# First tile's maxima in the streaming block, keys1 cleared during tile 0, V's scaling shared out anew

## The chip, the cores and the metric

One core of one Trainium2 chip. The metric is the time of one execution in microseconds on the device, the median of several runs. The engines are TensorE (PE), VectorE (DVE), ScalarE (ACT), GpSimd (POOL) and SyncE (SP), which here only issues DMAs. Each engine runs its own instructions in order, and they wait for one another through semaphores.

## The reference

The kernel computes two gated cross-attention layers on x (8 x 56 rows of 256) and a context (8 x 1500 rows of 256). The first layer takes nearly all the time:

```
q = (x @ Wq + bq) / 4;  k, v = (ctx @ Wkv + bkv)     # 16 heads of 16
q = fq_sym(q, per row and head); k = fq_sym(k, per row and head); v = fq_sym(v, per column over all keys)
attn = softmax(q k^T)            # 448 queries x 12000 keys per head: all batches attend to all keys
attn = fq_unsigned(attn, per row)                    # 0..255 times max/255
out  = (attn @ v) @ Wp + bp
```

`fq_sym(t)` is `round(t/s)*s` with `s = max|t|/127`. A quantised feed-forward layer, a second cross-attention over the raw context and an fp8 gated feed-forward layer follow. The mask hides nothing.

## The kernel before, in words

**Streaming block (lines 264 to 671).** The context comes in 24 chunks of 500 rows (CH, NCH). PE transposes a chunk and projects it on K and V. DVE takes the largest magnitude of every key row and head and rounds (`project`), PE turns the keys back, and ACT, DVE and POOL split the rounded keys in three bf16 parts: k1 (ACT, L464), the remainder r1 (DVE, `remainder`, L580), k2 (ACT, L466), k3 (POOL, L501). ACT's queue stores the three parts to DRAM (`store_keys`, L456); there are two buffers of each part, so chunk n's k1 waits until the stores of chunk n-2 have landed. V goes to `v_f32`; POOL adds its bias (L506), and DVE keeps column maxima (`chunk_max`, L594, with `fold`, L585).

After the last chunk DVE reduces the maxima to `vm` (L644), PE turns `vm`, DVE makes the scales (L653 to L656) and PE spreads them over all rows (L422). Then V, 96 column blocks (`v_f32[:, 0:96, :]`), is multiplied by 127/max and rounded. `V_PARTS` gives DVE four parts of 16 blocks that it writes as int16 (L265), which ACT converts to bf16 (L492). `V_POOL_PARTS` gives POOL two parts of 16 blocks that it scales in place (L265), which DVE rounds by adding and subtracting 1.5*2^23 (L670). Meanwhile SP, once all key parts are stored, loads the keys of head pair 0 into `keys[0]` in 30 slices (L185, `load_keys`).

**Attention block (lines 728 to 986).** 56 tiles (NT) of 128 query rows: 8 head pairs of 7 tiles (TPP). Each tile passes over 24 chunks of 500 keys twice: PE makes scores into `m_ps` (three banks) for the row maximum (`max_scores`, L848; DVE `largest`, L944, then `tile_max` and `bias`), and again into `x_ps` (four banks) for the exponential (`scores`, L856; ACT `weights`, L924, two chunks at a time). The maxima run 30 chunks (one tile and LEAD = 6) ahead of the exponentials. PE's order is written out: for two chunks the scores, then two chunks of maxima of the next tile, then the product with V (`weigh`, L868) of the chunk 20 back.

A unit is four chunks, six units to a tile (NU). ACT writes a unit of `probs` as bytes, SP transposes it by DMA into `words` (L784), POOL casts it to bf16 in two instructions (`unpack`, L828), and PE weighs it. There are three slots of each (RING): ACT's unit u waits until unit u-3 is transposed, SP's until unit u-3 is cast, POOL's until unit u-3 is weighed. The weighing of tile 0 begins at its chunk 22.

At the block's start SP issues 13 loads of the later layers' weights (L765 to L776), then goes round the units: transpose, then one slice of the keys of the next pair (L790) while there are slices left. `keys[0]` and `keys[1]` take turns by pair; the unused rows of each must be zero, which POOL writes at the block's start for `keys[1]` (L801) and SP waits for before its first unit. DVE starts with the 24 maxima of tile 0, the six of tile 1, and a mask pass over the fp8 weights (L970); POOL works on these weights after the units of tiles 1 to 40, one slice a tile (`weights_to_fp8`).

Of the kernel before, what the change touches and what calls it, by code (L numbers as in the profile page):

```python
# [20 lines left out]
ALLK = B * KEYS  # L21
# [74 lines left out]

V_PARTS = [(0, 16), (16, 32), (32, 48), (48, 64)]
V_POOL_PARTS = [(64, 80), (80, NKT)]
ROUND = 1.5 * 2.0 ** 23
# [29 lines left out]
def build(nc, x, ctx, g_xattn, g_ffn, Wq, bq, Wkv, bkv, Wp, bp, ffn_k, ffn_b,  # L129
# [9 lines left out]
    with ExitStack() as whole:  # L139
        def tensor(scope, name, shape, dt):  # L140
            return scope.enter_context(nc.sbuf_tensor(name, shape, dt))

        def psum(scope, name, shape, dt):
            return scope.enter_context(nc.psum_tensor(name, shape, dt))
# [27 lines left out]
        qT_stored, sq_stored, sq_loaded, sqr_ready, sq_ready = (sem(whole, n) for n in names)  # L172
        sq_rows = tensor(whole, "sq_rows", [NT, 128], F32)

        def load_chunk(sp, n):
# [13 lines left out]
        with ExitStack() as c:  # L189
# [34 lines left out]
            vmax = tensor(c, "vmax", [KT, VM_SLOTS, D], F32)  # L224
            vm = tensor(c, "vm", [KT, D], F32)
            vb = tensor(c, "vb", [128, 2, 2, 128], F32)
# [7 lines left out]
            def stage(n, dt):  # L234
# [12 lines left out]
            kv_ps = psum(c, "kv_ps", [128, 4, 512], F32)  # L247
            kT_ps = psum(c, "kT_ps", [128, 2, 512], F32)
            q_ps = kT_ps[0:RT, :, :].rearrange("p a b -> p (a b)")
            qT_ps = kT_ps[:, 1, 0:ROWS].bitcast(BF16).rearrange("p (h r) -> p h r", h=2)  # L250
# [5 lines left out]
             kT_ready, k1_ready, r1_ready, k2_ready, k3_ready, steps2, v_projected, v_biased, vmax_done) = (sem(c, n) for n in names)  # L256
            vc = tensor(c, "vc", [128, 3, 2], F32)
            names = ("vmax_ready", "vmT_ready", "vb_ready", "bc_ready", "steps2b", "rsv_ready", "v_rounded", "v_scaled", "v_converted",
                     "bias_steps", "bias_ready")
# [61 lines left out]
            def _(pe):  # L321
# [101 lines left out]
                m.then_inc(bc_ready, 1)  # L423

            @block.scalar
            def _(act):
# [61 lines left out]

                for i, (lo, hi) in enumerate(V_PARTS):
                    act.wait_ge(v_rounded, i + 1)  # L490
                    v = v_int[0:KT, lo * D:hi * D]
                    nc.scalar.activation(v, v.bitcast(I16), ACT.Copy).then_inc(v_converted, 1)  # L492

            @block.gpsimd
# [45 lines left out]
            def _(dve):  # L540
# [82 lines left out]
                def body(n, b, first=False, last=False):  # L623
                    if n == 0:
                        normalise_rows()
                    if n == 1:
                        quantise_queries()
                    if not first:
                        dve.wait_ge(kd_ready, n)
                    project(n, b)  # L630
                    if n == 1:
                        scales_out()
                    if n >= 2:
                        chunk_max(n - 2)
                    if not first:
                        remainder(n - 1, 1 - b)

                for n in range(NCH):
                    body(n, n % 2, first=n == 0)
# [4 lines left out]
                nc.vector.tensor_reduce(vm[:, :], vmax[:, 0:VM_SLOTS // 4, :].rearrange("p t d -> p d t"), AX_X, ALU.max).then_inc(vmax_ready, 1)  # L644
                remainder(NCH - 1, 1)

# [18 lines left out]
                for lo, hi in V_PARTS:  # L665
                    scale_values(nc.vector, v_int[0:KT, lo * D:hi * D].bitcast(I16).rearrange("p (t d) -> p t d", d=D), lo, hi,
                                 kv_ps[0:KT, 1, 0:D]).then_inc(v_rounded, 1)
                for i, (lo, hi) in enumerate(V_POOL_PARTS):
                    dve.wait_ge(v_scaled, i + 1)
                    nc.vector.tensor_scalar(v_int3[0:KT, lo:hi, :], v_f32[:, lo:hi, :], ROUND, ROUND, ALU.add, ALU.subtract) \  # L670
                        .then_inc(v_converted, 1)
# [51 lines left out]
        with ExitStack() as c:  # L723
# [4 lines left out]
            probsT = tensor(c, "probsT", [128, RING, 2, UB, 128], BF16)  # L728
            mx = tensor(c, "mx", [128, TPP, NCH], F32)
            m_tile = tensor(c, "m_tile", [128, NT], F32)  # L730
            nbias = tensor(c, "nbias", [128, NT], F32)
# [3 lines left out]
            names = ("scores_ready", "probs_ready", "mscores_ready",  # L735
                     "max_ready", "max_done", "bias_ready", "unpacked", "av_done", "o_copied",
                     "w8_loaded", "w8_power", "w8_steps")
            (scores_ready, probs_ready, mscores_ready,
             max_ready, max_done, bias_ready, unpacked, av_done, o_copied,
             w8_loaded, w8_power, w8_steps) = (sem(c, n) for n in names)  # L740
            flipped = [sem(c, f"flipped{j}") for j in range(RING)]
# [21 lines left out]
            def _(sp):  # L763
# [11 lines left out]
                sp.dma_start(bp_bc, bp.partition_broadcast(RT)).then_inc(fb_loaded, 16)  # L775
                sp.dma_start(wp, Wp.rearrange("(c p) n -> p c n", p=128)).then_inc(fb_loaded, 16)  # L776
                def body(n, pair, t):
                    if isinstance(n, int) and t == TPP - 1 and pair >= 1:
                        store_heads(sp, pair - 1)
                    for u in range(NU):  # L780
                        sp.wait_ge(probs_ready, EXPS * n + exps_through(UC * u + UC - 1))
                        if n * NU + u >= RING:
                            sp.wait_ge(unpacked, NU * n + u - RING + 1)
                        sp.dma_start_transpose(words[:, u % RING, :, :],  # L784
                                               probs[:, u % RING * UB:(u % RING + 1) * UB, :].rearrange("p t k -> p (t k)").bitcast(I16)) \
                            .then_inc(flipped[u % RING], 16)
# [7 lines left out]
                sp.wait_ge(pads_zero, 3 + KEY_PARTS)  # L794
                for n in range(NT):
# [3 lines left out]
            def _(pool):  # L799
                nc.gpsimd.memset(probs[:, :, BLK:BLK_PAD], 0).then_inc(pads_zero, 1)  # L800
                nc.gpsimd.memset(keys[1][:, :].bitcast(F32), 0.0).then_inc(pads_zero, 1)  # L801

# [27 lines left out]

                pool.wait_ge(pads_zero, 3 + KEY_PARTS)
# [72 lines left out]
            def _(act):  # L904
# [8 lines left out]
                def weights(n, ks):  # L913
# [4 lines left out]
                    if k == 0:  # L918
                        act.wait_ge(bias_ready, n + 1)
                    if k % UC == 0:  # L920
# [15 lines left out]
            def _(dve):  # L936
# [15 lines left out]
                def bias(n, pair=0):  # L952

                    dve.wait_ge(max_done, n + 1)
                    nc.vector.tensor_scalar(nbias[:, bass.ds(n, 1)], m_tile[:, bass.ds(n, 1)], sq_neg[:, bass.ds(n, 1)], LN255,
                                            ALU.mult, ALU.add).then_inc(bias_ready, 1)

# [615 lines left out]
```

## Time and profile before

| | |
|---|---|
| median of 3 runs | 1278.23 us (1277.74 to 1278.89) |
| profiled execution | 1279.67 us, span 1277.9 us |
| busy in the span | PE 91%, DVE 88%, ACT 74%, POOL 70% |
| streaming block | to about 286 us |
| attention block | 286 to about 1127 us |
| mean granted clock of TensorE | 0.962 of full |

The page shows busy time by engine and by slice of the span, the DMA queues, and the costliest groups of instructions. Further views list instructions in order of time, who waited for whom, and busy time, granted clock and DMA share of any stretch. Times are microseconds from the span's start; the line numbers are those of the kernel before.

### The profile page before, as it was taken

How to read it: one execution, taken by the hardware profiler on the slowest of the kernel's cores; microseconds unless marked ns; L12 is line 12 of the kernel's file. 1: busy time of each engine (PE TensorE's matmuls, PEld its weight loads, DVE VectorE, ACT ScalarE, POOL GpSimd, SP SyncE). 2: the span in 40 equal slices, each digit the busy share in tenths (PEclk: the TensorE clock that was granted, in tenths of full speed). 3: DMA queues.
4: the chain of work that ended last, by engine and by line, in shares of the span. 5: the costliest groups of instructions: out<-in, count | busy, mean ns of one | idle time of the engine just before them, and what ended most of it. 6: DMA issues, size and time to landing. Idle time of an engine off the chain costs nothing. (4 is left out here: it accounts for less than half of the span.)

```text
span 1277.9 us, 30924 instructions
## 1 busy us (share of the span) xinstructions
PE 1163.6 (91%) x10066; PEld 699.7 (55%) x10066; DVE 1120.4 (88%) x1974; ACT 943.1 (74%) x1527; POOL 895.0 (70%) x803
## 2 busy tenths in 40 slices
PE   5999999619999999999999999999999999868985
PEld 4888888502555555555555555555555555444552
DVE  3778888889999999999999999999999999564446
ACT  2344444343999999999999999999999999921113
POOL 1255545562899999999999889999988888830100
PEclk9999999855999999999999999999999999989997
DMA  4355555456776766766776776677777765679830
GB/s 154 120 190 205 191 202 187 132 122 185 135 140 113 140 138 123 139 143 128 134 140 130 129 142 138 124 142 141 120 141 142 119 113 107 120 198 279 246 73 15
DMA packets 418881, 184.65 MB, mean 144 GB/s; under 512 B 376291, under 2 KB 406011, under 8 KB 418792
## 3 DMA queue, kind: packets, MB, share of 16 engines
q1 hardware_dynamic: 394950, 151.66, 55.3%
q10 hardware_dynamic: 20386, 19.59, 4.6%
q0 software_dynamic: 3456, 12.29, 3.9%
q8 instruction: 46, 0.75, 0.2%
q14 instruction: 43, 0.35, 0.1%
HBM read 63.04 MB, written 32.35 MB: 75 GB/s over the span
## 5 line engine op out<-in xcount | busy, mean ns | idle before, releaser
L944 DVE TENSOR_REDUCE mx<-m_ps 128x500 f32 (+1 forms) x1344 | 800.9, 687 | 5.0 <-PE m_ps L848 4.8
L924 ACT ACTIVATE probs<-x_ps,nbias,sq_tile 128x1000 uint8<-128x1000 f32 x672 | 786.0, 1197 | 25.5 <-PE x_ps L856 13.9
L828 POOL CAST probsT<-words 125x1024 bf16<-125x1024 uint8 x672 | 673.7, 1041 | 92.7 <-PE o_ps L868 47.6
L848 PE MATMUL m_ps<-keys,q_stat 128*128 128x500 bf16 x1344 | 489.1, 382 | 30.3 <-PEq L673 23.3
L856 PE MATMUL x_ps<-keys,q_stat 128*128 128x500 bf16 x1344 | 400.3, 379 | 17.9 <-ACT probs L924 11.2
L868 PEld LDWEIGHTS o_ps<-v_int,probsT 125*128 125x128 bf16 x5376 | 294.0, 96 | 199.2 <-POOL probsT L828 5.1
L868 PE MATMUL o_ps<-v_int,probsT 125*128 125x32 bf16 x5376 | 321.1, 177 | 4.7 <-POOL probsT L828 4.6
L848 PEld LDWEIGHTS m_ps<-keys,q_stat 128*128 (+1 forms) x1344 | 130.4, 97 | 175.6 <-DVE mx L944 85.7
L391 PE MATMUL kv_ps<-wkv,v_int 128*125 128x256 f32 x768 | 181.8, 380 | 0.0
L391 PEld LDWEIGHTS kv_ps<-wkv,v_int 128*125 128x125 f32 x768 | 135.6, 189 | 23.2 <-issue 0.2
L924 ACT ACTIVATION_READ_ACCUMULATOR probs<-x_ps,nbias,sq_tile (+1 forms) x672 | 142.7, 212 | 0.0
L501 POOL TENSOR_TENSOR v_int<-v_int 128x1000 bf16<-128x1000 f32 x24 | 53.8, 2241 | 102.3 <-DVE v_int L574 89.8
L856 PEld LDWEIGHTS x_ps<-keys,q_stat 128*128 (+1 forms) x1344 | 80.4, 97 | 56.5 <-ACT probs L924 31.8
L506 POOL TENSOR_TENSOR v_f<-v_f,bkv_bc 125x1024 f32<-125x1024 f32 x24 | 56.5, 2357 | 38.6 <-DVE v_int L574 38.6
L443 ACT ACTIVATE v_f<-kv_ps 125x1024 f32 (+1 forms) x24 | 24.6, 1025 | 58.5 <-PE kv_ps L391 58.5
L466 ACT ACTIVATE v_int<-v_int 128x1000 bf16<-128x1000 f32 x24 | 24.9, 1037 | 53.1 <-DVE v_int L580 53.1
L564 DVE TENSOR_REDUCE ks<-kv_ps 125x64 f32<-125x1024 f32 x24 | 29.4, 1224 | 33.8 <-issue 18.9
L594 DVE TENSOR_REDUCE vmax<-v_f 125x256 f32<-125x1024 f32 x24 | 46.8, 1949 | 2.1 <-POOL v_f L506 2.0
L328 PE MATMUL cT_ps<-identf,v_int 125*128 125x125 f32 x192 | 26.2, 282 | 15.7 <-DMA v_int<-in_ctx 15.7
L1343 ACT ACTIVATE p<-bank,bst 120x500 f32<-120x500 f32 (+1 forms) x16 | 9.1, 583 | 41.9 <-DVE bst L1262 41.9
L433 ACT ACTIVATE v_int<-cT_ps 128x1000 f32<-128x1000 f32 x24 | 24.1, 1004 | 21.2 <-issue 19.3
L1110 POOL DMA_DIRECT2D v_int<-in_ctx x12 | 6.4, 544 | 40.9 <-PE bank L1470 33.6
(228 smaller groups left out, 801.0 us busy)
## 6 DMA issues: line engine op xcount, KB each, us to landing
kT_split<-v_int ACTq DMA_DIRECT2D x72, 250.0 KB, 3.2
keys<-kT_split SPq DMA_DIRECT2D x240, 75.0 KB, 2.6
v_int<-in_ctx SPq DMA_DIRECT2D x24, 500.0 KB
ctxT<-v_int SPq DMA_DIRECT2D x24, 500.0 KB, 4.3
v_int<-ctxT SPq DMA_DIRECT2D x4, 1500.0 KB, 8.0
keys<-ctxT SPq DMA_DIRECT2D x4, 1500.0 KB, 16.0
v_int<-in_ctx POOLq DMA_DIRECT2D x12, 500.0 KB, 12.9
words<-probs SPq DMA_TRANSPOSE x336, 3.3
```

What stands on the lines that cost most here:

```text
L328: m = pe.transpose(xT_ps[:, h, j * KT:(j + 1) * KT], ctx_in[b][:, j, h * 128:(h + 1) * 128], identf[0:KT, 0:KT])
L391: m = pe.matmul(kv_ps[0:KT, 2 * part + j // 2, (j % 2) * D:(j % 2 + 1) * D], ctxT[b][:, h, j * KT:(j + 1) * KT], wkv[:, h, part * D:(part ...
L501: nc.gpsimd.tensor_tensor(k3[b], r1[b], k2[b], ALU.subtract).then_inc(k3_ready, 1)
L506: nc.gpsimd.tensor_tensor(v, v, bkv_bc[:, D:2 * D].unsqueeze(1).to_broadcast([KT, KPC, D]), ALU.add) \
L564: nc.vector.tensor_reduce(ks[:, 0, :], projected, AX_X, ALU.max, apply_absolute_value=True).then_inc(steps2, 1)
L594: nc.vector.tensor_reduce(vmax[:, at:at + 1, :], v_f32[:, n * KPC:(n + 1) * KPC, :].rearrange("p t d -> p d t"), AX_X, ALU.max, apply_abso ...
L828: m = nc.gpsimd.tensor_copy(probsT[0:KT, u % RING, r, :, :], pairs[:, :, :, r])
L848: pe.matmul(m_ps[:, k % MB, 0:CH], q_flat[:, bass.ds(n * 128, 128)], keys[pair % 2][:, k * CH:(k + 1) * CH], start=True, stop=True).then_i ...
L856: m = pe.matmul(x_ps[:, k % XB, 0:CH], q_flat[:, bass.ds(n * 128, 128)], keys[pair % 2][:, k * CH:(k + 1) * CH], start=True, stop=True)
L868: m = pe.matmul(o_ps[:, 0:PP], probsT[0:KT, u % RING, i % 2, k % UC * KPC // 2 + i // 2, :], v_int3[0:KT, k * KPC + i, pair * PP:(pair + 1 ...
L924: nc.scalar.activation(probs[:, at:at + len(ks) * CH // BLK, 0:BLK].rearrange("p (a b) c -> p a b c", a=len(ks)), x_ps[:, k % XB:k % XB + ...
L944: nc.vector.tensor_reduce(mx[:, bass.ds(in_pair(n, pair), 1), k], m_ps[:, k % MB, 0:CH], AX_X, ALU.max).then_inc(max_ready, 1)
```

## The change

- The tensors `mx`, `m_tile`, `nbias` and four semaphores live for the whole kernel. The 24 maxima of tile 0, its maximum and its bias move to the end of the streaming block: PE makes the scores in three free PSUM banks once all slices of pair 0 are in, DVE reduces them behind its parts of V.
- DVE scales three parts of V, POOL three. ACT rounds two of POOL's parts in two passes, DVE the third. ACT runs one small exponential ahead of its conversions.
- In the last step of the loop the remainder of chunk 22 stands ahead of a maximum, and the remainder of chunk 23, before at the end, ahead of the last two.
- `keys[1]` is cleared in six pieces, each behind the casts of one unit of tile 0. SP no longer waits for it before its first unit but before the first slice of pair 1. These slices start with tile 1, two a unit for six units, then one.
- The mask pass goes to tile 5, the fp8 slices to tiles 7 to 46.
- The slices of pair 0 stand behind the last key stores, as before.

```diff
-V_PARTS = [(0, 16), (16, 32), (32, 48), (48, 64)]
-V_POOL_PARTS = [(64, 80), (80, NKT)]
+V_PARTS = [(0, 16), (16, 32), (32, 48)]
+V_POOL_PARTS = [(48, 64), (64, 80), (80, NKT)]
+V_ACT_ROUNDS = 2
...
+            first_scores = [kv_ps[:, 2, 0:CH], kv_ps[:, 3, 0:CH], kT_ps[:, 1, 0:CH]]
...
+                pe.wait_ge(v_projected, NCH)
+                pe.wait_ge(sq_ready, 1)
+                pe.wait_ge(q_loaded, 96)
+                pe.wait_ge(first_keys_loaded, 16 * KSLICES)
+                for k in range(NCH):
+                    if k >= MB:
+                        pe.wait_ge(max_ready, k - MB + 1)
+                    pe.matmul(first_scores[k % MB], q_stat[:, 0, 0:128], keys[0][:, k * CH:(k + 1) * CH], start=True, stop=True) \
+                        .then_inc(mscores_ready, 1)
...
+                def round_scaled(i):
+                    lo, hi = V_POOL_PARTS[i]
+                    act.wait_ge(v_scaled, i + 1)
+                    nc.scalar.activation(v_f32[:, lo:hi, :], v_f32[:, lo:hi, :], ACT.Copy, bias=ROUND).then_inc(v_shifted, 1)
+                    act.wait_ge(v_shifted, i + 1)
+                    nc.scalar.activation(v_int3[0:KT, lo:hi, :], v_f32[:, lo:hi, :], ACT.Copy, bias=-ROUND).then_inc(v_converted, 1)
+
+                act.wait_ge(sq_ready, 1)
+                nc.scalar.activation(exp_once[:, :], sq_tile[:, 0:1], ACT.Exp, scale=0.0)
+                convert(0)
+                convert(1)
+                round_scaled(0)
+                convert(2)
+                round_scaled(1)
...
                     project(n, b)
...
+                    if last:
+                        remainder(n - 1, 1 - b)
                     if n >= 2:
                         chunk_max(n - 2)
                     if not first:
-                        remainder(n - 1, 1 - b)
+                        remainder(n if last else n - 1, b if last else 1 - b)
...
-                remainder(NCH - 1, 1)
...
-                for i, (lo, hi) in enumerate(V_POOL_PARTS):
+                for k in range(NCH):
+                    dve.wait_ge(mscores_ready, k + 1)
+                    nc.vector.tensor_reduce(mx[:, 0:1, k], first_scores[k % MB], AX_X, ALU.max).then_inc(max_ready, 1)
...
+                for i, (lo, hi) in list(enumerate(V_POOL_PARTS))[V_ACT_ROUNDS:]:
...
+                def key_slices(pair, unit):
+
+                    if pair == 0 and unit < NU:
+                        return []
+                    if pair == 0 and unit < 2 * NU:
+                        return [2 * (unit - NU), 2 * (unit - NU) + 1]
+                    return [unit] if unit < KSLICES else []
...
-                        if pair < PAIRS - 1 and t * NU + u < KSLICES:
-                            if t == 0 and u == 0:
+                        slices = key_slices(pair, t * NU + u)
+                        if pair < PAIRS - 1 and slices:
+                            if slices[0] == 0:
                                 sp.wait_ge(scores_ready, EXPS * n + 1)
-                            load_keys(sp, pair + 1, [t * NU + u])
+                                sp.wait_ge(pads_zero, 2 + KEY_PARTS + NU)
+                            load_keys(sp, pair + 1, slices)
...
-                nc.gpsimd.memset(keys[1][:, :].bitcast(F32), 0.0).then_inc(pads_zero, 1)
...
                         unpack(n, u)
-                    if 1 <= n <= 5 * SLICES:
-                        weights_to_fp8(n - 1)
+                        if n == 0:
+                            part = slice(u * ALLK // NU, (u + 1) * ALLK // NU)
+                            nc.gpsimd.memset(keys[1][:, part].bitcast(F32), 0.0).then_inc(pads_zero, 1)
+                    if TPP <= n < TPP + 5 * SLICES:
+                        weights_to_fp8(n - TPP)
...
-                for k in range(NCH + LEAD):
+                for k in range(NCH, NCH + LEAD):
                     max_scores(*ahead(0, k, 0), 0)
...
-                for k in range(NCH):
-                    largest(0, k)
-                tile_max(0)
-                bias(0)
                 for k in range(LEAD):
                     largest(1, k)
-
-                dve.wait_ge(w8_loaded, 48)
-                nc.vector.tensor_scalar(w8[:, :].bitcast(I16), upper_halves(w8_in[:, :]), 0x7F80, None, ALU.bitwise_and) \
-                    .then_inc(w8_power, 1)
...
+                        if isinstance(n, int) and n == TPP - 2 and k == 2:
+                            dve.wait_ge(w8_loaded, 48)
+                            nc.vector.tensor_scalar(w8[:, :].bitcast(I16), upper_halves(w8_in[:, :]), 0x7F80, None, ALU.bitwise_and) \
+                                .then_inc(w8_power, 1)
```

## Rows read from the trace of the kernel before

**Rows 1.** Waits from 320 to 1110 us: total us, times, longest

```profile
ACT probs L924 <- DMA words<-probs: 8.7, 18, 1.0
...
DVE mx L944 <- PE m_ps L848: 2.7, 8, 0.8
```

**Rows 2.** The page's groups: busy us, mean ns, then idle before

```profile
L924 ACT ACTIVATE probs<-x_ps,nbias,sq_tile 128x1000 uint8<-128x1000 f32 x672 | 786.0, 1197 | 25.5 <-PE x_ps L856 13.9
```

**Rows 3.** Timeline of DVE, 251 to 302 us: start, duration, line, operation

```profile
251.38 1.91 DVE L594 TENSOR_REDUCE vmax<-v_f 125x256 f32<-125x1024 f32 x1 [0.38 <-POOL v_f L506]
...
255.92 1.19 DVE L580 TENSOR_TENSOR v_int<-kT_ps,v_int 128x1000 f32<-128x1000 f32 x1
...
258.68 1.68 DVE L654 TENSOR_SCALAR vc<-vc 128x2 f32<-128x2 f32 x1
...
260.59 0.43 DVE L656 COPY vb<-vc 128x512 f32<-128x512 f32 x1
...
264.20 17.41 DVE L265 TENSOR_TENSOR v_int<-v_f,kv_ps 125x4096 int16<-125x4096 f32 x4 [0.20 <-DMA kT_split<-v_int]
...
287.11 14.14 DVE L944 TENSOR_REDUCE mx<-m_ps 128x1 f32<-128x500 f32 x24 [1.09 <-PE m_ps L848]
```

**Rows 4.** Timeline of SP: first slice of pair 0, first and last of 13 loads

```profile
264.15 14.18 SPq L185 DMA_DIRECT2D keys<-kT_split  x30
...
286.31 0.90 SPq L765 DMA_DIRECT2D w_in<-in_L_ffn_w_gating  x2
...
296.94 0.43 SPq L776 DMA_DIRECT2D wkv<-in_L_xattn_Wp  x1
```

**Rows 5.** Timeline of DVE at the start of the regular attention

```profile
301.63 3.60 DVE L944 TENSOR_REDUCE mx<-m_ps 128x1 f32<-128x500 f32 x6
305.14 3.35 DVE L970 TENSOR_SCALAR w<-w_in 128x6144 int16<-128x6144 int16 x1
```

**Rows 6.** Timeline of ACT: the first two exponentials

```profile
305.00 1.19 ACT L924 ACTIVATE probs<-x_ps,nbias,sq_tile 128x1000 uint8<-128x1000 f32 x1 [1.92 <-PE x_ps L856]
...
306.66 1.19 ACT L924 ACTIVATE probs<-x_ps,nbias,sq_tile 128x1000 uint8<-128x1000 f32 x1 [0.39 <-PE x_ps L856]
```

**Rows 7.** Timeline of ACT and its queue, 247 to 272 us

```profile
247.54 3.11 ACTq L456 DMA_DIRECT2D kT_split<-v_int  x3
253.48 1.00 ACT L464 ACTIVATE v_int<-kT_ps 128x1000 bf16<-128x1000 f32 x1 [4.91 <-POOL v_int L501]
...
268.66 3.62 ACT L492 ACTIVATE v_int<-v_int 125x4096 bf16<-125x4096 int16 x1 [10.48 <-DVE v_int L265]
```

**Rows 8.** Timeline of POOL, 258 to 292 us

```profile
258.26 2.07 POOL L501 TENSOR_TENSOR v_int<-v_int 128x1000 bf16<-128x1000 f32 x1 [4.87 <-ACT v_int L466]
263.75 17.68 POOL L265 TENSOR_TENSOR v_f<-v_f,rsv_bc 125x4096 f32<-125x4096 f32 x2 [3.42 <-DVE rsv_bc L659]
...
286.46 5.10 POOL L801 MEMSET keys<- 128x6000 f32 x1
```

**Rows 9.** Stretches of 1 us: busy per engine, clock, DMA share, GB/s

```profile
279.00:280.00 1.00, 0.00 (x0) 0.00 (x0) 1.00 (x1) 1.00 (x1) 1.00 (x1) 0.50 0.55 82
...
301.00:302.00 1.00, 0.91 (x2) 0.10 (x1) 0.93 (x4) 0.21 (x1) 0.00 (x0) 0.50 0.40 130
```

**Rows 10.** Timeline of POOL in tile 0: the casts of one unit

```profile
323.04 2.02 POOL L828 CAST probsT<-words 125x1024 bf16<-125x1024 uint8 x2 [0.87 <-PE o_ps L868]
```

**Rows 11.** All transposes (L784): from issue to landing

```profile
DMA to landing us min/median/max: 3.0/3.3/5.4
```

**Rows 12.** Stretches of 0.5 us, columns as in rows 9 (PE first, then PEld)

```profile
243.50:244.00 0.50, 0.25 (x3) 0.02 (x1) 0.50 (x1) 0.46 (x1) 0.00 (x0) 1.00 0.00 0
...
246.50:247.00 0.50, 0.00 (x0) 0.00 (x0) 0.50 (x1) 0.00 (x0) 0.50 (x2) 0.78 0.00 0
...
309.00:309.50 0.50, 0.36 (x1) 0.13 (x2) 0.50 (x2) 0.00 (x0) 0.00 (x0) 0.50 0.34 72
...
315.00:315.50 0.50, 0.50 (x4) 0.27 (x3) 0.50 (x2) 0.30 (x3) 0.00 (x0) 0.95 1.09 214
```

More of the change, by code:

```diff
@@ L173, in build @@
         sq_rows = tensor(whole, "sq_rows", [NT, 128], F32)
+        mx = tensor(whole, "mx", [128, TPP, NCH], F32)
+        m_tile = tensor(whole, "m_tile", [128, NT], F32)
+        nbias = tensor(whole, "nbias", [128, NT], F32)
+        names = ("mscores_ready", "max_ready", "max_done", "row_bias_ready")
+        mscores_ready, max_ready, max_done, row_bias_ready = (sem(whole, n) for n in names)
         def load_chunk(sp, n):
@@ L224, in build @@
             vmax = tensor(c, "vmax", [KT, VM_SLOTS, D], F32)
-            vm = tensor(c, "vm", [KT, D], F32)
+            vm = vmax[:, VM_SLOTS // 4, :]
             vb = tensor(c, "vb", [128, 2, 2, 128], F32)
@@ L257, in build @@
             vc = tensor(c, "vc", [128, 3, 2], F32)
+            exp_once = tensor(c, "exp_once", [128, 1], F32)
+            v_shifted = sem(c, "v_shifted")
             names = ("vmax_ready", "vmT_ready", "vb_ready", "bc_ready", "steps2b", "rsv_ready", "v_rounded", "v_scaled", "v_converted",
@@ L487, in _, with convert @@
                     store_keys(NCH - 2 + b, b)
-                for i, (lo, hi) in enumerate(V_PARTS):
+                def convert(i):
+                    lo, hi = V_PARTS[i]
                     act.wait_ge(v_rounded, i + 1)
@@ L635, in body @@
                     if not first:
-                        remainder(n - 1, 1 - b)
+                        remainder(n if last else n - 1, b if last else 1 - b)
                 for n in range(NCH):
-                    body(n, n % 2, first=n == 0)
+                    body(n, n % 2, first=n == 0, last=n == NCH - 1)
                 chunk_max(NCH - 2)
@@ L643, in _ @@
                 fold(VM_SLOTS // 2)
-                nc.vector.tensor_reduce(vm[:, :], vmax[:, 0:VM_SLOTS // 4, :].rearrange("p t d -> p d t"), AX_X, ALU.max).then_inc(vmax_ready, 1)
-                remainder(NCH - 1, 1)
+                nc.vector.tensor_reduce(vm, vmax[:, 0:VM_SLOTS // 4, :].rearrange("p t d -> p d t"), AX_X, ALU.max).then_inc(vmax_ready, 1)
                 step = Steps(dve, steps2b)
@@ L667, in _ @@
                                  kv_ps[0:KT, 1, 0:D]).then_inc(v_rounded, 1)
-                for i, (lo, hi) in enumerate(V_POOL_PARTS):
+                for k in range(NCH):
+                    dve.wait_ge(mscores_ready, k + 1)
+                    nc.vector.tensor_reduce(mx[:, 0:1, k], first_scores[k % MB], AX_X, ALU.max).then_inc(max_ready, 1)
+                dve.wait_ge(max_ready, NCH)
+                nc.vector.tensor_reduce(m_tile[:, 0:1], mx[:, 0:1, :], AX_X, ALU.max).then_inc(max_done, 1)
+                dve.wait_ge(max_done, 1)
+                nc.vector.tensor_scalar(nbias[:, 0:1], m_tile[:, 0:1], sq_neg[:, 0:1], LN255, ALU.mult, ALU.add).then_inc(row_bias_ready, 1)
+                for i, (lo, hi) in list(enumerate(V_POOL_PARTS))[V_ACT_ROUNDS:]:
                     dve.wait_ge(v_scaled, i + 1)
@@ L728, in build @@
             probsT = tensor(c, "probsT", [128, RING, 2, UB, 128], BF16)
-            mx = tensor(c, "mx", [128, TPP, NCH], F32)
-            m_tile = tensor(c, "m_tile", [128, NT], F32)
-            nbias = tensor(c, "nbias", [128, NT], F32)
             x_ps = psum(c, "x_ps", [128, XB, 512], F32)
@@ L734, in build @@
             o_ps = psum(c, "o_ps", [128, 512], F32)
[L735 to L740, printed above, removed]
+            names = ("scores_ready", "probs_ready", "unpacked", "av_done", "o_copied", "w8_loaded", "w8_power", "w8_steps")
+            scores_ready, probs_ready, unpacked, av_done, o_copied, w8_loaded, w8_power, w8_steps = (sem(c, n) for n in names)
             flipped = [sem(c, f"flipped{j}") for j in range(RING)]
@@ L786, in body @@
                             .then_inc(flipped[u % RING], 16)
-                        if pair < PAIRS - 1 and t * NU + u < KSLICES:
-                            if t == 0 and u == 0:
+                        slices = key_slices(pair, t * NU + u)
+                        if pair < PAIRS - 1 and slices:
+                            if slices[0] == 0:
                                 sp.wait_ge(scores_ready, EXPS * n + 1)
-                            load_keys(sp, pair + 1, [t * NU + u])
+                                sp.wait_ge(pads_zero, 2 + KEY_PARTS + NU)
+                            load_keys(sp, pair + 1, slices)
                     if isinstance(n, int) and t == TPP - 1 and pair >= 1:
                         regroup_heads(sp, pair - 1)
-                sp.wait_ge(pads_zero, 3 + KEY_PARTS)
+                sp.wait_ge(pads_zero, 2 + KEY_PARTS)
                 for n in range(NT):
@@ L829, in unpack @@
                     m.then_inc(unpacked, 1)
-                pool.wait_ge(pads_zero, 3 + KEY_PARTS)
                 for n in range(NT):
@@ L918, in weights @@
                     if k == 0:
-                        act.wait_ge(bias_ready, n + 1)
+                        act.wait_ge(row_bias_ready, n + 1)
                     if k % UC == 0:
@@ L955, in bias @@
                     nc.vector.tensor_scalar(nbias[:, bass.ds(n, 1)], m_tile[:, bass.ds(n, 1)], sq_neg[:, bass.ds(n, 1)], LN255,
-                                            ALU.mult, ALU.add).then_inc(bias_ready, 1)
+                                            ALU.mult, ALU.add).then_inc(row_bias_ready, 1)
                 def copy_out(n):
```

## The prediction

> **What bounds the kernel now.** I read the busy shares over time first (VectorE nine tenths or more from 300 us to the end of the attention), then the waits of that stretch, then the timeline from 243 to 320 us, where the change works. Inside the attention VectorE is the bound: in 790 us it waited 2.7 us for TensorE, 0.8 at the longest, while ScalarE waited 8.7 us for transposed probabilities, 1.0 at the longest [rows 1]. So a stall of ScalarE of 1.0 comes through to VectorE as 0.8, and time is won or lost there only as VectorE's stream starts earlier, does less, or idles. One exponential (two chunks) takes 786.0/672 = 1.17 us at full clock [rows 2].
>
> Ahead of the attention the reader is to see one chain: VectorE scales V from 264.20 to 281.61 [rows 3], rounds two parts, the block changes at 286.31 [rows 4], 24 maxima of tile 0 run from 287.11 to 301.25 [rows 3], six maxima of tile 1 from 301.63, then the 3.35 us mask pass of the fp8 weights to 308.49 [rows 5], and only there begins the regular body. The first exponential starts at 305.00 [rows 6].
>
> **The change, part by part.** (1) The end of the streaming block. The remainder of chunk 23 now stands ahead of the maxima of chunks 22 and 23. It needs ScalarE's copy of chunk 23, which stood at 253.48 because its buffer was still being stored by the DMAs issued at 247.54 [rows 7]. The remainder of chunk 22 moves up too, past a 1.9 us maximum, so those stores go out a little earlier (I take 0.8; bounds 0 and 1.9). VectorE then waits for the copy until about 253.7, where before it worked, and runs 1.2 (remainder) + 1.95 (chunk 22) + 4.6 (251.38 to the end of the reduction at 256.0: chunk 23, folds, reduction) = 261.45 for V's column maxima, 5.4 late [rows 3]. Something comes back: the tiny scale step at 258.68 took 1.68 us, as long as GpSimd's subtraction (258.26 to 260.33) ran beside it; that subtraction is now over before [rows 3, 8]. Maxima to that step: 1.6 before (257.11 to 258.68), taken as 1.3 without the transpose of the query scales; the step and the reciprocal 0.4; from the copy at 260.59 to the scaling 3.6, less a 0.2 wait. So V's scaling starts at 261.45 + 1.3 + 0.4 + 3.4 = 266.5 instead of 264.20 (bounds 264.5 and 267.5).
>
> The key stores gain: remainder to subtraction 2.3, subtraction 2.07, to the first key slice 3.8 [rows 3, 4, 8]; from 253.7 that gives 261.9 instead of 264.15. The 30 slices moved for 15.4 us (to about 279.55) [rows 4, 9], so they are in at 277.3.
>
> (2) The tail. VectorE scales three parts, not four: 3 x 4.35 = 13.05 to 279.6 [rows 3]. The keys are there, so the 24 maxima take their old 14.2 to 293.8, tile maximum and bias 0.4, one rounding part at most 2.35 (281.61 to 286.31 held two and the exit): 296.5. GpSimd's three parts of 8.84 [rows 8] end at 292.9, before VectorE needs them. ScalarE is last: its first conversion starts 4.46 after V's scaling, each pass is 3.62 [rows 7], the second can't start before 275.3, and two conversions, two passes, one conversion, two passes stand in a row: 275.3 + 6 x 3.68 = 297.4. The block changes at 297.65, 11.3 later than before.
>
> (3) The start of the attention. From the change of block the first maximum took 0.8, six maxima 3.6, and the first exponential came 3.37 after the first of the six [rows 3 to 6]. Now: exponentials from 297.65 + 4.2 = 301.85, the body from 302.05. Against 308.49 VectorE is **6.4 ahead**. The half-clock phase (1.66 us from one exponential to the next [rows 6]) is met either way; its VectorE idle is left even. The preloaded exponential table is worth nothing: before it loaded at 301.8 while the scores were not yet there.
>
> (4) The mask pass goes to tile 5, where VectorE has no idle time: **+3.35** [rows 5]. GpSimd casts there almost without pause, a cast is 1.01 [rows 10], and the tiny step of part 1 shows VectorE held until GpSimd's instruction ends; between 0 and 1.0 I take **+0.5**. The Trainium skill (SBUF — State Buffer, Who interferes with whom) gives this a reason: VectorE's faster modes and GpSimd need the same pair of ports, and whoever starts first keeps it for the whole instruction. By that rule the pass costs 3.35 to 4.4 and stops GpSimd meanwhile; without it 3.35.
>
> (5) First stall. SP's 13 weight loads still stand at the head of its queue: issued from 286.31 to 297.37, 11.1 us [rows 4], moving until about 301.4, 15.1 after the block's start [rows 9]. Before, 14 us of maxima covered them; that cover is gone. Now the first transpose is wanted at 301.85 + 1.7 + 1.2 = 304.75 but SP reaches it at 308.75, with the loads in front until 312.75. A transpose lands 3.3 after its issue at the median [rows 11]. Bounds for this one: 312.1 (nothing in front counts) and 316.0 (3.3 after the drain); the loads were visibly still moving 4 us after the last was issued, so I take 2.1 behind the drain, 314.85, since a part of the 3.3 is its own issue. ScalarE may run three units (six exponentials) ahead of the transposes. Its seventh would start at 301.85 + 8.6 = 310.45 (six steps between 1.17 and 1.66). Stall 4.4, of which VectorE sees **4.1** (1.4 to 5). 
> (6) Second stall. keys1's clearing, 5.10 us in the shade of the maxima before [rows 8], is six pieces of 0.85, each behind the casts of one unit of tile 0 (2.02 [rows 10]). From 314.85 the six units take 6 x 2.87 = 17.2: cleared at 332.05. SP waits for that behind its seventh transpose, and its eighth stands behind this wait and two slices (0.6 each): issued at 333.3, landed at 336.6 (338.7 with the longest landing, 5.4). ScalarE's 21st exponential needs it and would start at 314.85 + 14 x 1.17 = 331.2. Stall 5.4, VectorE **5.1** (3.5, if the first stall doesn't happen, to 7.2). Were GpSimd not late here, weighing would be next: it needs the sixth unit's casts at about 330.
>
> (7) Fp8 slices of GpSimd, six tiles later, and the slices of keys of pair 1: the same instructions behind the same covers. All idle time of VectorE after 320 us is 2.7 [rows 1], so they move the time by less than that either way; I take 0.
>
> Sum: -6.4 + 3.35 + 0.5 + 4.1 + 5.1 = **+6.6**. TensorE's clock comes on top: the granted clock fell 3.05 us after the last matmul (243.75 to 246.8) and rose 5.9 after they ran densely again (309.14 to 315.0) [rows 12]. In both stalls TensorE idles some 4.6 and 5.4 us, longer than that. A fall in the first is paid out of the second stall, which counts from the transpose. In the second it costs 5 us of steps at up to twice 1.17, 2.4 at most; I take 1.2. Together +7.8. The working stands on the profiled run (1279.67, span 1277.9), 0.1% above the median of 1278.23; on the median it gives **1286.0**.
>
> **Rivals.** A: the weights don't hold the transpose; the first stall is 1.4: +3.9 + 1.2, 1283.3. For it: no row shows a transpose held by loads; against it: its start 4 us ahead of their end. B: the clearing is done in time for SP, only the first stall remains: -6.4 + 3.85 + 4.1 = +1.5, **1279.7**. It needs the eighth transpose landed before 331.2; against it stand 17.2 us of casts and clearing in one queue. C, the other side: the ring of three units hides both delays, since ScalarE needs nothing of the late transposes until its seventh and 21st exponential. It decides if the first transpose lands 12.8 after the block's start and the eighth before 331.2; price 0 instead of 9.2: -2.6, and -4.6 if V's scaling starts at 264.5. About **1275**. D: the clock falls in the second stall and again in the pause of the mask pass in tile 5 (TensorE idle for some 3 us, about what the fall took): +6.6 + 2 x 2.4, and a landing of 5.4: **1291**.
>
> **How the numbers follow.** Forecast 0.60, A 0.12, B 0.10, C 0.10, D 0.08. A run tells a difference from none at about 0.2%, 2.6 us. Faster: most of C, 0.08. Same: B with the rest of C and the low ends of A and the forecast, 0.12. Slower: 0.80. The likeliest case alone spans 1281 to 1291; to leave no more than 2 in 10 out the range goes down to B: 1278 to 1291.
>
> **What would show it.** The block change near 297.6 with ScalarE's second rounding pass as its last work; a wait of VectorE of some 5 us ahead of chunk 23's remainder; the first exponential near 301.9; ScalarE waiting over 3 us for transposes ahead of the seventh and the 21st exponential; SP's eighth transpose only after the sixth clearing piece; the mask pass in tile 5 with 3.3 us or more. Wrong I would be if the first transpose lands within 13 us of the block's start, or if the eighth is issued before the sixth clearing piece ends.

## The result, and the profile after

The changed kernel takes 1288.55 us (median of 6 runs, 1287.22 to 1292.54); the kernel before, in its runs of the same comparison, 1278.49 (6 runs, 1277.46 to 1279.48). The ratio is 1.0083 with an interval of 1.0067 to 1.0098: **10 us slower**, where 7.8 were forecast and 1286.0 stood on record. The profiled execution took 1287.47, its span is 1285.7.

Timeline of VectorE at the end of the streaming block and the start of the attention (start us, duration, line, operation, and in brackets the idle time before and who ended it); it answers to [rows 3, 5].

```profile
253.98 1.20 DVE L616 TENSOR_TENSOR v_int<-kT_ps,v_int 128x1000 f32<-128x1000 f32 x1 [4.84 <-ACT v_int L483]
...
262.75 0.17 DVE L691 TENSOR_SCALAR vc<-vc 128x2 f32<-128x2 f32 x1
...
266.48 13.07 DVE L274 TENSOR_TENSOR v_int<-v_f,kv_ps 125x4096 int16<-125x4096 f32 x3
...
297.78 3.61 DVE L992 TENSOR_REDUCE mx<-m_ps 128x1 f32<-128x500 f32 x6 [1.19 <-PE m_ps L896]
...
316.98 1.26 DVE L992 TENSOR_REDUCE mx<-m_ps 128x1 f32<-128x500 f32 x2 [5.44 <-PE m_ps L896]
```

The reader is to see the first half of the prediction here: the wait ahead of the last remainder, the tiny scale step at 0.17 where it was 1.68, V's scaling at 266.48, and then a hole of 5.44 in the first tile. ScalarE (its last rounding pass, and the first, seventh and 21st exponential; [rows 6, 7]) shows where the hole comes from:

```profile
293.07 3.62 ACT L520 ACTIVATE v_int<-v_f 125x4096 bf16<-125x4096 f32 x1
...
301.16 1.19 ACT L972 ACTIVATE probs<-x_ps,nbias,sq_tile 128x1000 uint8<-128x1000 f32 x1 [4.47 <-PE x_ps L904]
...
314.18 1.19 ACT L972 ACTIVATE probs<-x_ps,nbias,sq_tile 128x1000 uint8<-128x1000 f32 x1 [5.41 <-DMA words<-probs]
...
335.61 1.19 ACT L972 ACTIVATE probs<-x_ps,nbias,sq_tile 128x1000 uint8<-128x1000 f32 x1 [3.54 <-DMA words<-probs]
```

SP's queue beside it [rows 4]: first and last weight load, seven transposes (their durations as one group), the first two key slices, the eighth transpose.

```profile
296.95 0.90 SPq L802 DMA_DIRECT2D w_in<-in_L_ffn_w_gating  x2
...
306.93 0.43 SPq L813 DMA_DIRECT2D wkv<-in_L_xattn_Wp  x1
307.46 19.42 SPq L829 DMA_TRANSPOSE words<-probs  x7
331.30 0.80 SPq L191 DMA_DIRECT2D keys<-kT_split  x2
332.20 1.23 SPq L829 DMA_TRANSPOSE words<-probs  x1
```

The eighth transpose is issued 1 us after the sixth piece of the clearing, which ended at 331.2:

```profile
330.30 0.93 POOL L882 MEMSET keys<- 128x1000 f32 x1
```

In tile 5 stands the mask pass, with VectorE waiting after it:

```profile
386.06 3.35 DVE L1025 TENSOR_SCALAR w<-w_in 128x6144 int16<-128x6144 int16 x1
389.33 2.43 DVE L992 TENSOR_REDUCE mx<-m_ps 128x1 f32<-128x500 f32 x4
392.06 1.26 DVE L992 TENSOR_REDUCE mx<-m_ps 128x1 f32<-128x500 f32 x2 [0.30 <-PE m_ps L896]
393.94 1.26 DVE L992 TENSOR_REDUCE mx<-m_ps 128x1 f32<-128x500 f32 x2 [0.62 <-PE m_ps L896]
395.73 5.36 DVE L992 TENSOR_REDUCE mx<-m_ps 128x1 f32<-128x500 f32 x9 [0.52 <-PE m_ps L896]
```

The waits from 320 to 1110 us [rows 1] (total, times, longest) have grown, DVE's by 6.5:

```profile
ACT probs L972 <- DMA words<-probs: 11.8, 15, 3.5
DVE mx L992 <- PE m_ps L896: 9.2, 13, 3.3
```

A good ruler for "where" is VectorE's tile maximum, one per tile. Tiles 1, 2, 3, 6, 12 and 14, of the kernel before and then of the changed one:

```profile
320.90 0.17 DVE L950 TENSOR_REDUCE m_tile<-mx 128x1 f32<-128x24 f32 x1
335.15 0.17 DVE L950 TENSOR_REDUCE m_tile<-mx  x1
349.50 0.18 DVE L950 TENSOR_REDUCE m_tile<-mx  x1
...
393.78 0.17 DVE L950 TENSOR_REDUCE m_tile<-mx 128x1 f32<-128x24 f32 x1
...
482.17 0.18 DVE L950 TENSOR_REDUCE m_tile<-mx  x1
...
511.37 0.20 DVE L950 TENSOR_REDUCE m_tile<-mx 128x1 f32<-128x24 f32 x1
```

```profile
319.24 0.17 DVE L998 TENSOR_REDUCE m_tile<-mx 128x1 f32<-128x24 f32 x1
333.79 0.17 DVE L998 TENSOR_REDUCE m_tile<-mx  x1
352.96 0.17 DVE L998 TENSOR_REDUCE m_tile<-mx  x1
...
401.01 0.17 DVE L998 TENSOR_REDUCE m_tile<-mx 128x1 f32<-128x24 f32 x1
...
487.93 0.17 DVE L998 TENSOR_REDUCE m_tile<-mx  x1
...
520.88 0.17 DVE L998 TENSOR_REDUCE m_tile<-mx 128x1 f32<-128x24 f32 x1
```

The changed kernel is 1.7 ahead at tile 1 with the first stall already paid, 3.5 behind at tile 3 (second stall), 7.2 behind at tile 6 (mask), 5.8 at tile 12, since the kernel before loses a little there, and 9.5 at tile 14. That last step, 3.7 in two tiles, the prediction had put at 0.

### The profile page after: what moved, and what is told of

Read it like the earlier page. It is cut to its first block and busy times, and to the rows that moved or that the text cites. A ratio compares the mean times of both kernels' runs of the same rounds, so it can differ in the third digit from the quotient of the medians.

```text
span 1285.7 us, 30939 instructions
## 1 busy us (share of the span) xinstructions
PE 1164.0 (91%) x10066; PEld 699.2 (54%) x10066; DVE 1113.2 (87%) x1972; ACT 954.6 (74%) x1531; POOL 908.7 (71%) x809
## 5 line engine op out<-in xcount | busy, mean ns | idle before, releaser
L992 DVE TENSOR_REDUCE mx<-m_ps 128x500 f32 (+1 forms) x1320 | 785.5, 670 | 17.2 <-PE m_ps L896 16.8
L896 PE MATMUL m_ps<-keys,q_stat 128*128 128x500 bf16 x1320 | 480.5, 381 | 13.0 <-DVE mx L992 5.6
L616 DVE TENSOR_TENSOR v_int<-kT_ps,v_int 128x1000 f32<-128x1000 f32 x24 | 28.6, 1190 | 7.9 <-ACT v_int L483 7.7
```

Source lines behind the costliest of these rows:

```text
L616: nc.vector.tensor_tensor(r1[b], kT_ps[:, :, 0:CH], k1[b], ALU.subtract).then_inc(r1_ready, 1)
L896: pe.matmul(m_ps[:, k % MB, 0:CH], q_flat[:, bass.ds(n * 128, 128)], keys[pair % 2][:, k * CH:(k + 1) * CH], start=True, stop=True).then_i ...
L992: nc.vector.tensor_reduce(mx[:, bass.ds(in_pair(n, pair), 1), k], m_ps[:, k % MB, 0:CH], AX_X, ALU.max).then_inc(max_ready, 1)
```

## The experiments

Each time below is a median; "before" is the kernel before in the same comparison (1278.45; 1279.14 for the last three runs). The intervals are those of the ratio to it. The first four runs say which delay belongs to which stall.

**Weight loads behind tile 2.**

```
-                (13 loads ahead of the first transpose)
+                    if n == 2: weight_loads()      # behind tile 2's transposes
```

> The changed kernel with SP's thirteen weight loads issued behind tile 2 instead of ahead of the first transpose; nothing else. My theory: in the first stall the 7th exp waits because SP issues weights until 307.4, so the first transpose is issued 3.5 us after its four chunks are there. Then the first transpose is issued at about 304, lands at about 307, the 7th exp comes at about 308.7 without a wait: 5.4 us back at the first stall. The second stall (3.5 us now) moves forward with the rest and keeps 3 to 5 us. Time: 4 to 5.5 us below the changed kernel (about 1283.5). Rival (the first transposes are slow by themselves, or POOL's casts or the half clock hold the ring's slots): no more than 1.5 us come back (1287 to 1289).

1295.16, ratio 1.0132 (1.0117 to 1.0148): 6.6 above the changed kernel, a miss for both theories. The first stall is gone as expected: the tile maximum of tile 1 comes at 312.57. But the same thirteen loads, behind tile 2, cost ScalarE more than they did ahead of the first, 12.24 for 5.41: SP issues them for 10.7 us, and the transpose behind them lands 6.8 after its own issue. SP and ScalarE there:

```profile
352.05 0.94 SPq L803 DMA_DIRECT2D w_in<-in_L_ffn_w_gating  x2
...
362.18 0.43 SPq L814 DMA_DIRECT2D wkv<-in_L_xattn_Wp  x1
362.71 2.93 SPq L830 DMA_TRANSPOSE words<-probs  x1
```

```profile
329.64 1.19 ACT L975 ACTIVATE probs<-x_ps,nbias,sq_tile 128x1000 uint8<-128x1000 f32 x1 [4.85 <-DMA words<-probs]
...
369.67 1.19 ACT L975 ACTIVATE probs<-x_ps,nbias,sq_tile 128x1000 uint8<-128x1000 f32 x1 [12.24 <-DMA words<-probs]
```

My expectation had moved the heap and forgotten that nothing covers it there either. The second stall is 4.85 now: with the first gone, the pace needs the clearing earlier than GpSimd has it.

**Weight loads from GpSimd's queue.**

```
-                sp.dma_start(w8_in..., ...)      # 13 loads, SP
+                pool.dma_start(w8_in..., ...)    # the same, GpSimd, block's start
```

> The changed kernel with the same thirteen loads at the same place in time, but issued from POOL's queue, where POOL has nothing to do until the first transposed probabilities land. The theory that SP's queue alone holds the transpose: like the run with late loads, 4 to 5 us below the changed kernel. Rival, that the bytes of the weights on the DMA engines hold the first transposes whatever queue issues them: landing stays at 6 us or more and the stall stays above 3 us, less than 2 us below the changed kernel, while the late loads gain their 4 to 5.

1287.56, ratio 1.0069 (1.0055 to 1.0083): not to be told from the changed kernel. SP now issues the first transpose at 302.70, 4.8 earlier than in the changed kernel; the longest landing is 12.4, and the seventh exponential comes no earlier:

```profile
315.15 1.19 ACT L972 ACTIVATE probs<-x_ps,nbias,sq_tile 128x1000 uint8<-128x1000 f32 x1 [7.87 <-DMA words<-probs]
```

```profile
L816 SPq DMA_TRANSPOSE words<-probs x12: 1231/1240/5870, 302.7 to 343.6; - x12
...
DMA to landing us min/median/max: 3.0/3.4/12.4
```

So the rival holds in the main (its other half, a gain from the late loads, did not come): it is the weights on the move that hold the first transpose, whichever queue issues them; SP's 10 us of issues are not the limit at this place. The Trainium skill (DMA: Bandwidth & Descriptors, Queues, rings and completion order) says that descriptors of one ring are taken in ring order, and that a DMA engine takes turns between queues, packet by packet. Ring order is no reason here, since the loads now stand in another queue; with the turns the trace agrees. Counted by queue in its record of DMA packets, from 308 to 313 us 511 packets of the loads (1387 KB) and 510 of the transposes (131 KB, 256 bytes each) went out, one for one; from 315 to 316, with the loads gone since 314.1, 1152 packets of the transposes did. So being alone on its queue did not free the transpose: turns that are equal in packets gave it a tenth of the bytes that the loads got. The first of its packets went out only at 307.0, 4.3 after the issue; why so late, no run shows.

**Clearing in one piece at the block's start.**

```
+                nc.gpsimd.memset(keys[1][:, :].bitcast(F32), 0.0)     # GpSimd, ahead of tile 0
-                        if n == 0: ... memset(keys[1][:, part] ...)   # a sixth behind each unit
```

> The changed kernel with the second key buffer cleared in one piece at the start of the block, where POOL is idle until 314, instead of a sixth behind each unit of tile 0. My theory: SP then does not wait for the clearing (until 331.2) ahead of the 8th transpose; the 21st exp's wait of 3.5 us and DVE's of 3.3 go, and POOL's casts of the first tile are 5.6 us less behind. Time: 3 to 4.5 us below the changed kernel (about 1284.5). Rival, that two key slices behind each transpose or POOL's casts are late anyway: less than 1 us (1288).

1283.63, ratio 1.0035 (1.0021 to 1.0049): 4.9 below the changed kernel. ScalarE's longest wait around the 21st exponential is left at 0.6:

```profile
336.29 1.19 ACT L970 ACTIVATE probs<-x_ps,nbias,sq_tile 128x1000 uint8<-128x1000 f32 x1 [0.46 <-DMA words<-probs]
339.29 1.19 ACT L970 ACTIVATE probs<-x_ps,nbias,sq_tile 128x1000 uint8<-128x1000 f32 x1 [0.56 <-DMA words<-probs]
```

So the second stall is the clearing's, as step (6) has it.

**Late loads and early clearing together.** (The two edits above.)

> Both: loads behind tile 2, clearing at the start of the block. Theory: both stalls go, 8 to 10 us below the changed kernel, 1279 to 1280.5, about the kernel before, since the mask pass in tile 5 (4 us) and the late fp8 slices (2 to 4) are still paid while the first tile's gain (6 us ahead at the first exp) is kept. Rival, that one delay only uncovers the next (the ring of three slots and the half clock at the start of the attention): the gains do not add up, 1283 or more.

1288.20, ratio 1.0079 (1.0065 to 1.0092): a miss, for the reason the late loads showed. Both first stalls are gone, the tile maximum of tile 2 comes at 326.24, 8.9 ahead of the kernel before, and one heap takes it all back:

```profile
363.94 1.19 ACT L973 ACTIVATE probs<-x_ps,nbias,sq_tile 128x1000 uint8<-128x1000 f32 x1 [12.38 <-DMA words<-probs]
```

**The loads in pieces** (on top of the early clearing).

```
-                (13 loads at once)
+                        if n >= 2 and pieces:          # 22 pieces of at most 256 KB,
+                            to, of, s = pieces.pop(0)  # one behind each transpose
+                            sp.dma_start(to, of).then_inc(s, 16)
```

> As the run with both (late loads, early clearing), but the weights come in 22 pieces of at most 256 KB, one behind each transpose from tile 2 on, where the run before issued all thirteen at once behind tile 2 and stood 12.4 us on ACT (12.9 on DVE) in tile 3. Theory: it is the 10.4 us of issues and the bytes in one heap that hold a transpose, wherever the heap stands; in pieces, a transpose is late by one issue (0.5) and one piece at most, which the ring's slack mostly hides. Time: 1288.2 - 12.4 = 1275.8, from 1274.5 to 1277.5: 2 to 3 us under the kernel before. Rival, that every piece holds the transpose behind it and the ring has no slack: 22 times 0.3 or more, 1281 to 1284.

1278.02, ratio 0.9993 (0.9981 to 1.0004): 10.5 below the changed kernel, no difference from before. DVE's waits for TensorE from 296 to 700 us sum to 7.4, 2.3 at the longest. The theory holds, but the expected 2 to 3 us under the kernel before did not come. The pieces still cost some 1.9 (the maxima of tiles 2 and 5 come at 327.18 and 372.13, less 3 x 14.35), and the mask pass and the fp8 slices remain, which the next two runs price on the kernel before.

**Fp8 slices late, alone** (the kernel before).

```
-                    if 1 <= n <= 5 * SLICES:
-                        weights_to_fp8(n - 1)
+                    if TPP <= n < TPP + 5 * SLICES:
+                        weights_to_fp8(n - TPP)
```

> The kernel before with one line changed: GpSimd's forty fp8 slices in tiles 6 to 45 instead of 1 to 40. The prediction priced this shift at 0 (bound 2.7). Theory from the trace of the changed kernel: the eight 2.77 us slices then meet an attention that runs at a tight pace and stall it in tiles 12 to 14, about 4 us, where the kernel before lost about 2 us in tiles 5 to 11: 1 to 3 us slower than before. Rival: no change (within 0.5).

1280.91, ratio 1.002 (1.001 to 1.003): 2.5 slower. The tile maxima 12, 13 and 14 show where, 15.54 and 17.45 apart instead of 14.35:

```profile
480.13 0.17 DVE L950 TENSOR_REDUCE m_tile<-mx  x1
495.67 0.16 DVE L950 TENSOR_REDUCE m_tile<-mx 128x1 f32<-128x24 f32 x1
513.12 0.17 DVE L950 TENSOR_REDUCE m_tile<-mx 128x1 f32<-128x24 f32 x1
```

**Mask pass to tile 5 as well** (the kernel before, with the slices moved).

```
-                (mask pass ahead of the body)
+                        if n == TPP - 2 and k == 2: (mask pass)
```

> The kernel with the fp8 slices moved, and the mask pass of 3.35 us moved as well: from DVE's start of the attention block to tile 5, as in the change. Theory (step 4 of the prediction): the pass costs 3.35 plus 0.5 to 0.9 in tile 5 and gives 3.35 back at the start, so 0.5 to 1 us slower than with the fp8 slices alone. Rival: at the start it stood beside ACT's own lag and cost nothing there, so that moving it costs the whole 3.9 to 4.2.

1284.16, ratio 1.0043 (1.003 to 1.0056): 3.2 above the run before it, between theory and rival. The trace is nearer to the theory: its tile 1 takes 15.42 (303.04 to 318.46) where the run with the slices alone took 19.00, so 3.6 come back at the start; tile 6's maximum takes 19.43 where it took 14.35, so 5.1 are paid. That makes 1.5; the last tile's copy (1130.83 against 1129.05) says 1.8. The profiled run, 1281.96, is the fastest of its six, so that the trace can't show what the medians have above that; it stays open.

**The tail shared out anew** (on the pieces).

```
-                        remainder(23); chunk_max(22); chunk_max(23); folds
+                        chunk_max(22); chunk_max(23); remainder(23); folds
+                round_here(0)             # DVE rounds GpSimd's first part ahead of the maxima
-V_POOL_PARTS = [(48, 64), (64, 80), (80, NKT)]
+V_POOL_PARTS = [(48, 64), (64, 80), (80, 88), (88, NKT)]   # ACT 1 and 2, DVE 0 and 3
```

> The run with the loads in pieces, and in the streaming block: DVE takes the last two chunks' V maxima in the 4.84 us in which it waited for the last remainder's input (remainder behind them, ahead of the folds), and the rounding is shared out anew: DVE rounds GpSimd's first part before the maxima, ACT the second and half of the third, DVE the last half (8 key tiles). Theory: the scaling starts 3 to 3.5 us earlier; the maxima do not, since keys land at 279.2; the block's end is then set by DVE's half rounding behind the maxima (about 295.0) in place of 296.7: 1 to 1.7 us below the run with the loads in pieces. Rival: POOL's parts, slowed by DVE's passes beside them, or later key slices push the maxima: no gain, or up to 1.5 us worse.

1281.30, ratio 1.0022 (1.0013 to 1.0031): 3.3 above the run with the pieces. The rival had the direction, but allowed at most 1.5, and had GpSimd slowed by VectorE's passes; here VectorE was held first. The rounding ahead of the maxima, 2.28 in the changed kernel at L714, where GpSimd had finished, took 6.65 while GpSimd scaled. VectorE, then GpSimd:

```profile
278.24 6.65 DVE L708 TENSOR_SCALAR v_int<-v_f 125x4096 bf16<-125x4096 f32 x1
```

```profile
282.70 6.57 POOL L274 TENSOR_TENSOR v_f<-v_f,rsv_bc 125x2048 f32<-125x2048 f32 x1
...
289.23 4.51 POOL L274 TENSOR_TENSOR v_f<-v_f,rsv_bc 125x2048 f32<-125x2048 f32 x1
```

VectorE's pass came in while GpSimd's second part ran (to 282.70), and ended 2.19 after that part did; GpSimd's third part, begun at 282.70, took 2.06 longer than the fourth of the same shape. So each held the other in turn.

**The same without that rounding.** (Only the order of remainder and maxima differs from the run with the pieces.)

> The run with the loads in pieces, with the last remainder behind the last two chunks' V maxima, as in the tail run, but the rounding shared as in the changed kernel (none on DVE ahead of the maxima). In the tail run DVE's 2.28 us rounding took 6.65 us while GpSimd scaled, and the tile's maximum came 4.7 us later than with the loads in pieces. Theory: that pass alone did it; without it the tile's maximum is back at 294.2, within 0.5, and the time is that of the run with the loads in pieces, or up to 1 us below (1277 to 1278). Rival, that the new order itself delays the keys: it stays at 1280 or more.

1278.89, ratio 1.0001 (0.9991 to 1.001), that of the run with the pieces; the tile's maximum is back at 294.24. So the pass beside GpSimd alone did it. This is the rule that the prediction took from the Trainium skill (SBUF — State Buffer, Who interferes with whom); the trace agrees, with 4.4 us of VectorE's and 2.1 of GpSimd's beside it.

**Fp8's first step in sixteen slices** (on the pieces).

```
+                    part, cut, j = (0, 2 * SLICES, k) if k < 2 * SLICES else (k // SLICES - 1, SLICES, k % SLICES)
+                    cols = slice(j * W8 // cut, (j + 1) * W8 // cut)
```

> The run with the loads in pieces, with GpSimd's first eight fp8 slices (2.77 us each, behind whose run ACT and DVE lose 3.3 us in tile 14) cut in sixteen, one per tile; all fp8 work is then 48 slices in tiles 7 to 54. Theory: a tile leaves GpSimd about 2.4 us beside its casts, 2.77 is over it and 1.4 under it, so the loss in tiles 11 to 15 (about 5 us) goes: 1273 to 1275.5. Rival, that another engine paces these tiles: no change (1277.5 to 1278.5).

1275.37, ratio 0.9965 (0.9952 to 0.9978): **faster than both kernels**, as expected. A slice takes 1.49 to 1.51, and ScalarE's waits for transposed probabilities from 320 to 1110 us fall to 3.1, VectorE's for TensorE to 1.2, less than before the change [rows 1]:

```profile
444.64 1.49 POOL L869 TENSOR_SCALAR w<-w 128x384 bf16<-128x384 bf16 x1
```

```profile
ACT probs L981 <- DMA words<-probs: 3.1, 9, 0.7
...
DVE mx L1001 <- PE m_ps L905: 1.2, 2, 0.6
```

**The mask in eight pieces too.**

> The run with the sixteen slices, with the mask pass of tile 5 cut in eight, one behind every second maximum. Theory: the 3.35 us of work on the engine that paces a tile stay, the clock's fall behind the 3 us gap on PE goes: tile 5 costs 3.4 to 3.8 in place of 4.6, 0.8 to 1.2 us below the run with sixteen slices. Rival: eight starts cost what the clock gives back: no change.

1274.87, ratio 0.9974 (0.9963 to 0.9985): not to be told from the run with the mask in one piece, as the rival had it. The granted clock stayed full through the tile (1.00 from 373 to 393.5, where its mean was 0.57 from 382 to 386 with the pass in one piece). But five pieces took 0.54 or 0.55, and three, beside GpSimd's casts, 1.20 to 1.31, 6.5 in sum for 4.08; the tile took 20.18, in one piece 19.21.

## Why the prediction was right, and where its sizes were off

(1) Right. The wait for the copy (to 253.98 for 253.7), V's scaling (266.48 for 266.5) and the slices (262.23 for 261.9) came as worked out.

(2) Right within 0.7: ScalarE's second rounding is the last work, to 296.69 (297.4), the block changes at 296.95 (297.65).

(3) The first exponential at 301.16 (301.85). From the first of six maxima (297.78 for 301.63) and the mask pass of 3.35 that no longer follows them, VectorE is 7.2 ahead; 6.4 were taken. Step (2)'s 0.7 is nearly all of the difference.

(4) Mis-sized: the tile of the mask pass takes 19.35, 5.0 over the 14.35 of its neighbours; 3.85 were taken. The pass itself is 3.35, with none of the 0.5 that the step added for GpSimd: VectorE began first, and GpSimd's pair of casts beside it stretched from 2.02 to 5.07. TensorE idled 3.23 us meanwhile, and the granted clock fell, which the prediction had only in rival D:

```profile
386.23 5.07 POOL L874 CAST probsT<-words 125x1024 bf16<-125x1024 uint8 x2 [0.31 <-PE o_ps L916]
```

```profile
390.06 0.60 PE L896 MATMUL m_ps<-keys,q_stat 128*128 128x500 bf16 x1 [3.23 <-DVE mx L992]
```

Stretches of the changed kernel (busy PE, PEld, DVE, ACT, POOL; clock; DMA share; GB/s), during and after the half clock, in which VectorE waited three times for scores, 1.44 in sum:

```profile
389.00:395.00 6.00, 4.94 (x31) 2.18 (x32) 5.08 (x9) 2.55 (x4) 4.33 (x4) 0.50 0.23 44
396.00:400.00 4.00, 4.00 (x49) 2.22 (x45) 4.00 (x8) 4.00 (x8) 3.69 (x4) 1.00 0.36 70
```

(5) The place was right, the size 5.4 for 4.4: the transpose landed at about 314.15 (314.85), but the seventh exponential would have started at 308.8 and not at 310.45, since the first came 0.7 earlier and the clock was full from 303.3 on. Of the two causes that the step put in a row, SP's queue and the loads on the move, the runs left one: with SP free the first transpose landed no earlier, at about 315.1.

(6) The place was right (the clearing's end at 331.2 for 332.05, the transpose at 332.20 for 333.3), the size 3.5 for 5.4. The clock fell in the first stall too, from about 313.5 to 320.4, and the exponentials behind it ran late. So the 21st would have started at 332.1 (331.2): the fall in the first stall was paid out of the second, as the step on the clock says.

(7) This is the step that failed: "the same instructions behind the same covers ... I take 0". The late slices alone cost 2.5 on the kernel before, just under the 2.7 that bounded them. The cover is GpSimd's slack of a tile, 14.35 less six units of 2.02, or 2.2. A 2.77 us slice leaves GpSimd a little later in each tile: in the changed kernel the slices start 14.8 apart (438.75, 453.59, 468.40). Then SP came to wait for GpSimd's casts (the transpose of 503.67 stood 4.35 behind the one before it), that transpose landed 4.9 later, and TensorE's clock fell again between 511.5 and 514.9:

```profile
498.73 2.77 POOL L857 TENSOR_SCALAR w<-w 128x768 bf16<-128x768 bf16 x1
```

```profile
510.83 1.26 DVE L992 TENSOR_REDUCE mx<-m_ps 128x1 f32<-128x500 f32 x2 [1.88 <-PE m_ps L896]
```

Slices of half the length end it. The early slices were not free either: the kernel before loses 3.4 in tiles 5 to 11 (363.94 to 467.83, less 7 x 14.35) where the kernel with late slices loses 0.3; that one loses 6.2 in tiles 12 to 17 (465.40 to 557.70, less 6 x 14.35) where the kernel before loses 0.6. The difference, 2.5, is what the runs show. Why the same slices cost more six tiles later is not settled.

The rivals: A and C fall with the seventh exponential's 5.41, B with the 21st's 3.54. D had the clock's second fall right, and with it half of what the forecast lacked. With the measured sizes the working reads -7.2 + 5.4 + 4.8 (second stall: 333.79 to 352.96, less 14.35) + 5.0 + 2.5 = +10.5, against +9.2 at the last tile's copy (1135.54 for 1126.33) and 10.1 in the medians; the 2.5 comes from another kernel. That the forecast of 7.8 came as near as it did is in part luck: the lead and the second stall with its clock (6.3 taken) were 0.8 and 1.5 better than forecast, the first stall, the mask pass and the slices 1.3, 1.2 and 2.5 worse.

## What to carry to other kernels

A cover that is removed has several clients: taking 14 us of maxima out of the block's start uncovered weight loads, a clearing and a mask pass, and the first two had to be given a new place before the lead of 8.9 us could be kept in part. A heap of loads is better cut than moved: behind tile 2 the same bytes cost ScalarE 12.4 us in one heap and VectorE some 2 in pieces of one per transpose. And here an engine with 2 us of slack per tile took slices of 1.5 almost without loss and paid for slices of 2.8 some tiles later.

## What was not expected of the hardware

A transpose issued while 5 MB of loads from another engine's queue were moving landed 12.4 us after its issue, its packets of 256 bytes taking turns one for one with theirs; the median is 3.4. A VectorE rounding of 2.28 took 6.65 beside GpSimd's scaling, and pieces of the mask pass of 0.55 took up to 1.31 beside its casts. Within a pause of TensorE of 3.23 us (to 390.06) the granted clock went from full to 0.50, and stayed there for some 7 us (388.6 to 395.5).
